# First four slots of an attention projection stage in another order: gate products one slot ahead, value products inside slots 2 to 4

## What was changed

In slots 0 to 3, which get a loop body of their own:

- The gate products of slot s+1 are issued in slot s, into banks 4 and 5 (`PS0`, `PS1`), which the attention uses only from slot 4 on; their exponentials, clamps and logarithms move with them.
- The eight value products of tile 0 leave the end of slot 3: three go into slot 2, three into slot 3 and two into slot 4, through banks 6 and 7, each with its copy on ScalarE.
- The first four row blocks of `x` are normalised into the still empty buffer of Wv, and transposed through banks 3 to 6 without waiting for one another. Later ones are squared in slot s (block s+4), before their normalisation at the end of the slot, and transposed in the middle of the next slot.
- The weight pieces arrive in another order (V 0 and V 1 ahead of Q 3 and K 3), the blocks of `x` between others of them, and the casts change engines: Q 1 to 3 go from VectorE to ScalarE, V 2 from VectorE to GpSimd, the K casts on GpSimd go behind the first K multiplication of a slot. The first cast, of G 0, is done in two halves.

The diff, cut to its core (left out are waits that follow from it and the deletion of a few branches):

```diff
     def xwcount(n):
...
+    def xnbuf(n):
+        return WV[:, n, :] if n < 4 else XN[n % 2][:, :]
+
+    def xbank(n):
+        return 3 + n if n < 4 else 3
+
+    def vbank(n):
+        return 6 + n % 2
+
     def xbuf(n):
...
     def xsem(n):
-        return ("d_xf0", "d_xf1", "d_xf23", "d_xf23", "d_xf0", "d_xf1", "d_xf23", "d_xf0")[n] if n < 8 else "d_xp%d" % (n % 2)
+        return ("d_xf0", "d_xf1", "d_xf23", "d_x2e", "d_xf0", "d_xf1", "d_xf23", "d_xf0")[n] if n < 8 else "d_xp%d" % (n % 2)
     def xcount(n):
-        return (16, 16, 32, 32, 32, 32, 48, 48)[n] if n < 8 else 16 * (n // 2 - 3)
-
-    WJOBS = tuple((m, b) for b in range(4) for m in ("G", "Q", "K")) + tuple(("V", b) for b in range(4))
+        return (16, 16, 16, 16, 32, 32, 32, 48)[n] if n < 8 else 16 * (n // 2 - 3)
+
+    WJOBS = (("G", 0), ("Q", 0), ("K", 0), ("G", 1), ("Q", 1), ("K", 1), ("G", 2), ("Q", 2), ("K", 2),
+             ("G", 3), ("V", 0), ("V", 1), ("Q", 3), ("K", 3), ("V", 2), ("V", 3))
     WDST = {"G": WG, "Q": WQ, "K": WK, "V": WV}
-    VCASTS = (("Q", 0), ("Q", 1), ("Q", 2), ("Q", 3), ("V", 2), ("V", 3))
-    SCASTS = (("G", 0),)
-    GCASTS = (("K", 0), ("G", 1), ("K", 1), ("G", 2), ("K", 2), ("G", 3), ("K", 3), ("V", 0), ("V", 1))
+    VCASTS = (("Q", 0), ("V", 3))
+    SCASTS = (("G", 0, 0), ("G", 0), ("Q", 1), ("Q", 2), ("Q", 3))
+    GCASTS = (("K", 0), ("G", 1), ("K", 1), ("G", 2), ("K", 2), ("G", 3), ("V", 0), ("V", 1), ("K", 3), ("V", 2))
     def wcast(m, b):
...
         def xtr(n):
             e.wait_ge(S["v_xn"] if n < NS else S["v_hn"], n % NS + 1)
-            if n > 0:
+            if n > 3:
                 e.wait_ge(S["v_ht"], min(n, NS))
...
             for kc in range(NKC):
-                i = e.transpose(PTB[:, kc * 128:(kc + 1) * 128], XN[n % 2][:, kc * 128:(kc + 1) * 128],
+                i = e.transpose(PKB[xbank(n)][:, kc * 128:(kc + 1) * 128], xnbuf(n)[:, kc * 128:(kc + 1) * 128],
                                 CN["ident"][:, :])
...
             def fproj(bank, wt, m, h, done):
                 if s < 4:
-                    e.wait_ge(*wcast(m, h // 2))
+                    if s == 0 and m == "G" and h == 0:
+                        e.wait_ge(S["s_cw"], 1)
+                    else:
+                        e.wait_ge(*wcast(m, h // 2))
                 for kc in range(NKC):
...
-            def vproj(bank, half, j=j):
-                if s == 3 and j == 0:
-                    e.wait_ge(*wcast("V", 2 * half))
-                    e.wait_ge(*wcast("V", 2 * half + 1))
+            def vproj(bank, half, j=j, ht=ht):
                 for kc in range(NKC):
...
                 i.then_inc(S["p_v"], 1)
+
+            def vfirst(n):
+                if n in (0, 4):
+                    e.wait_ge(*wcast("V", n // 2))
+                    e.wait_ge(*wcast("V", n // 2 + 1))
+                if n >= 2:
+                    e.wait_ge(S["s_v"], n - 1)
+                vproj(PK[vbank(n)], n // 4, n % 4, HT[0])
             def wout(bank, half):
...
             def scores(g):
                 e.wait_ge(S["g_q"], 8 * mt + 4 * g + 4)
+                if 2 * m + g == 0:
+                    e.wait_ge(S["s_u"], 8)
                 if 2 * m + g > 0:
...
+            if s < 4:
+                if s == 0:
+                    fproj(PS0, WG, "G", 0, "p_g")
+                    fproj(PS1, WG, "G", 1, "p_g")
+                e.wait_ge(S["s_k"], 2 * s)
+                fproj(P0, WQ, "Q", 2 * s, "p_q")
+                if s == 3:
+                    vfirst(3)
+                e.wait_ge(S["s_q"], 2 * s)
+                fproj(P1, WK, "K", 2 * s, "p_k")
+                ssq(2 * s)
+                e.wait_ge(S["s_k"], 2 * s + 1)
+                fproj(P1, WQ, "Q", 2 * s + 1, "p_q")
+                ssk(2 * s)
+                if s > 0:
+                    xtr(s + 3)
+                e.wait_ge(S["s_q"], 2 * s + 1)
+                fproj(P0, WK, "K", 2 * s + 1, "p_k")
+                if s < 3:
+                    e.wait_ge(S["s_u"], 2 * s + 1)
+                    fproj(PS0, WG, "G", 2 * s + 2, "p_g")
+                    e.wait_ge(S["s_u"], 2 * s + 2)
+                    fproj(PS1, WG, "G", 2 * s + 3, "p_g")
+                if s == 2:
+                    vfirst(0)
+                ssq(2 * s + 1)
+                if s == 2:
+                    vfirst(1)
+                ssk(2 * s + 1)
+                if s == 2:
+                    vfirst(2)
+                if s == 3:
+                    vfirst(4)
+                    xtr(7)
+                    vfirst(5)
+                continue
...
             if pj:
-                if s > 0:
-                    e.wait_ge(S["s_k"], 2 * s)
+                e.wait_ge(S["s_k"], 2 * s)
                 if w > 0:
                     e.wait_ge(S["v_x2"], 2 * w)
+                fproj(P0, WG, "G", 2 * j, "p_g")
                 if s == 4:
+                    vfirst(6)
+                    e.wait_ge(S["s_q"], 2 * s)
+                else:
                     e.wait_ge(S["s_v"], 2 * s)
-                fproj(P0, WG, "G", 2 * j, "p_g")
-                if s >= 4:
-                    e.wait_ge(S["s_v"], 2 * s)
-                elif s > 0:
-                    e.wait_ge(S["s_q"], 2 * s)
                 fproj(P1, WG, "G", 2 * j + 1, "p_g")
+                if s == 4:
+                    vfirst(7)
             if gl:
...
             if pj:
-                if s >= 4:
-                    e.wait_ge(S["s_q"], 2 * s + 2)
-                    vproj(P1, 0)
+                e.wait_ge(S["s_q"], 2 * s + 2)
+                vproj(P1, 0)
                 ssq(2 * s + 1)
...
                 inter(1, 1)
-            if s == 3:
-                for i in range(8):
-                    if i == 0:
-                        e.wait_ge(S["s_q"], 2 * s + 2)
-                    elif i == 1:
-                        e.wait_ge(S["s_k"], 2 * s + 2)
-                    else:
-                        e.wait_ge(S["s_v"], i - 1)
-                    vproj((P1, P0)[i % 2], i // 4, i % 4)
-            if s >= 4 and pj:
+            if pj:
                 e.wait_ge(S["s_v"], 2 * s + 1)
...
         def x2norm(n):
-            e.wait_ge(S["d_x2e"], 16 * (n + 1))
+            e.wait_ge(S["d_x2e"], 16 * (n + 2))
             e.tensor_scalar(HN[n % 2][:, :], HN[n % 2][:, :], ST[:, 32 + n:33 + n], 32.0,
...
         def xnorm(n):
             e.wait_ge(S["g_r"], n + 1)
-            if n >= 2:
+            if n >= 6:
                 e.wait_ge(S["p_x"], n - 1)
-            e.tensor_scalar(XN[n % 2][:, :], xbuf(n), ST[:, n:n + 1], 32.0,
+            e.tensor_scalar(xnbuf(n), xbuf(n), ST[:, n:n + 1], 32.0,
                             ALU.mult, ALU.mult).then_inc(S["v_xn"], 1)
         def hevict(n):
...
             e.tensor_tensor(HT[(n // 4) % 2][:, :, (n % 4) * 128:(n % 4 + 1) * 128],
-                            PTB[:, :].rearrange("p (c n) -> p c n", n=128),
+                            PKB[xbank(n)][:, :].rearrange("p (c n) -> p c n", n=128),
                             GA[:, :].rearrange("p c -> p c ()").broadcast_to([128, NKC, 128]),
...
         hevict(0)
+        hevict(1)
         xnorm(2)
-        hevict(1)
         xnorm(3)
...
             ka, kb, kc_ = early(s)
+            if s < 4:
+                if s == 0:
+                    umin(0)
+                    umin(1)
+                scan(2 * s)
+                scan(2 * s + 1)
+                dqk(2 * s)
+                if s < 3:
+                    umin(2 * s + 2)
+                    umin(2 * s + 3)
+                if s > 0:
+                    hevict(s + 3)
+                dqk(2 * s + 1)
+                if s == 3:
+                    vcast("V", 3)
+                xnorm(s + 4)
+                if s == 3:
+                    hevict(7)
+                continue
             if gl:
...
         def xsq(n):
             e.wait_ge(S[xsem(n)], xcount(n))
-            if n >= 2:
+            if n >= 6:
                 e.wait_ge(S["p_x"], n - 1)
-            e.activation(XN[n % 2][:, :], xbuf(n), AF.Square,
+            e.activation(xnbuf(n), xbuf(n), AF.Square,
                          accum_out=ST[:, n:n + 1]).then_inc(S["s_ss"], 1)
         def scast(m, b):
...
             e.wait_ge(sem, n)
-            e.copy(dst, src).then_inc(S["s_cw"], 1)
+            for c in ((slice(0, 128), slice(128, 256)) if (m, b) == ("G", 0) else (slice(0, 256),)):
+                e.copy(dst[:, :, c], src[:, :, c]).then_inc(S["s_cw"], 1)
...
                     e.wait_ge(S["v_scan"], h - 1)
-                e.activation(UF[h % 2][:, :], (P0, P1)[h % 2][:, :], AF.Exp, scale=-1.0).then_inc(S["s_u"], 1)
+                e.activation(UF[h % 2][:, :], ((PS0, PS1) if h < 8 else (P0, P1))[h % 2][:, :], AF.Exp, scale=-1.0).then_inc(S["s_u"], 1)
             def lnu(h):
...
-            def vcopy(half, j=j):
-                n = 4 * half + j if s == 3 else 8 * t + 2 * j + half
+            def vcopy(half):
+                n = 8 * t + 2 * j + half
```

(114 more changed lines are left out.)

## The computation

```python
h = rmsnorm(x, g_attn)
q = l2norm((h @ Wq).reshape(B, T, 16, 64))     # W*: [1024, 1024]
k = l2norm((h @ Wk).reshape(B, T, 16, 64))
v = (h @ Wv).reshape(B, T, 16, 64)
alpha = sigmoid(h @ Wg).reshape(B, T, 16, 64)
def step(S, inp):                              # scan over T
    a_t, k_t, v_t, q_t = inp
    S = a_t[..., None] * S + k_t[..., None] * v_t[..., None, :]
    return S, einsum('bhkv,bhk->bhv', S, q_t)
x = x + scan(step) @ Wo
x = x + (silu(rmsnorm(x, g_ffn) @ w1) * (rmsnorm(x, g_ffn) @ w2)) @ w3
...
```

## Where the time went without the edit

| | before |
|---|---|
| median of 3 runs | 2062.45 us |
| lowest to highest | 2062.19 to 2066.25 us |
| the profiled execution's own time | 2065.52 us |
| its span in the profile (slowest core, core 5) | 2064.0 us |
| spans of the eight cores | 2053.6 to 2064.0 us |
| TensorE busy | 1970.0 us (95% of the span) |
| VectorE busy | 1156.1 us (56%) |
| ScalarE busy | 837.2 us (41%) |
| GpSimd busy | 560.8 us (27%) |

### Profiler output for the unedited kernel

The page is one execution under the profiler, slowest core; times in us unless marked ns, Lnnn a source line. Parts: engine busy times, 40 slices in busy tenths (PEclk is TensorE's granted clock), DMA queues, the critical chain, the costliest instruction groups (busy, mean ns, idle before and its releaser), DMA issues.

```text
span 2064.0 us, 43732 instructions; the slowest of 8 cores (2053.6 to 2064.0 us)
## 1 busy us (share of the span) xinstructions
PE 1970.0 (95%) x14624; PEld 952.6 (46%) x14624; DVE 1156.1 (56%) x2045; ACT 837.2 (41%) x1519; POOL 560.8 (27%) x743
## 2 busy tenths in 40 slices
PE   5799999999999998999999999999999999899998
PEld 2244444444444444444444444444444444784333
DVE  4757777777787885343333334243333323676776
ACT  4656666666666551202112020201102010786776
POOL 3524444344433332100100000000000001455664
PEclk9999999999999999999999999999999999999999
DMA  9545766745521237390623517000010106436533
GB/s 259 156 65 70 94 93 91 92 68 88 88 60 37 63 110 197 125 144 26 78 62 49 96 19 112 25 23 31 23 41 13 41 2 209 151 116 183 164 136 123
DMA packets 97750, 187.03 MB, mean 91 GB/s; under 512 B 17776, under 2 KB 45552, under 8 KB 95696
## 3 DMA queue, kind: packets, MB, share of 16 engines
q0 software_dynamic: 37504, 74.46, 24.4%
q1 hardware_dynamic: 60032, 109.79, 16.6%
HBM read 192.25 MB, written 75.86 MB: 130 GB/s over the span
## 4 chain that ended last, share of the span: by engine, by line
PE 78%; DVE 8%; issue 5%; DMA 4%; ACT 3%; SPq 1%; DVEq 0%; POOL 0%; ACTq 0%; POOLq 0%
PE PK L570 14%; PE PK L576 14%; PE PK L648 11%; PE PK L334 10%; PE PK L771 5%; PE PK L343 5%; PE PK L353 4%; PE PK L715 3%; PE PK L753 3%; DMA XSL<-xsd 3%; DVE BF L874 2%; PE PK L699 2%; DVE AM L906 1%; PE PK L395 1%; DVE SS L921 1%
## 5 line engine op out<-in xcount | busy, mean ns | idle before, releaser
L1377 ACT ACTIVATE SL<-PK 128x512 bf16<-128x512 f32 (+1 forms) x176 | 105.1, 597 | 762.9 <-PE PK L570 737.0
L1034 DVE TENSOR_TENSOR UB<-SL,PK 128x512 bf16<-128x512 bf16 x168 | 115.3, 686 | 387.7 <-PE PK L576 386.1
L570 PE MATMUL PK<-H,W 128*128 128x512 bf16 x1344 | 317.7, 379 | 0.4 <-issue 0.4
L576 PE MATMUL PK<-H,W 128*128 128x512 bf16 x1344 | 317.5, 379 | 0.0
L648 PE MATMUL PK<-W,UB 128*128 128x512 bf16 x1344 | 298.2, 379 | 3.1 <-DVE ZB L1100 3.1
L576 PEld LDWEIGHTS PK<-H,W 128*128 128x128 bf16 x1344 | 131.5, 98 | 158.6
L648 PEld LDWEIGHTS PK<-W,UB 128*128 128x128 bf16 x1344 | 128.4, 98 | 159.8 <-issue 10.9
L570 PEld LDWEIGHTS PK<-H,W 128*128 128x128 bf16 x1344 | 127.9, 98 | 147.0 <-issue 3.4
L1536 POOL TENSOR_TENSOR QT<-QR,EQ 128x512 bf16<-128x512 bf16 x64 | 75.8, 1184 | 407.6 <-ACT EQ L1295 407.6
L334 PE MATMUL PK<-HT,WQ 128*128 128x512 bf16 x512 | 121.9, 381 | 8.2 <-ACT UF L1241 6.0
L353 PE MATMUL PK<-WO,OT 128*128 128x512 bf16 x512 | 122.8, 383 | 0.7 <-ACT QR L1259 0.6
(11 more groups left out here) (173 smaller groups left out, 3142.3 us busy)
## 6 DMA issues: line engine op xcount, KB each, us to landing
y<-OU SPq DMA_DIRECT2D x32, 512.0 KB, 3.4
w12d<-w POOLq DMA_DIRECT2D x10, 1024.0 KB, 16.3
W<-w12d POOLq DMA_DIRECT2D x5, 2048.0 KB, 11.7
x2d<-permreg SPq DMA_DIRECT2D x32, 256.0 KB, 2.1
xsd<-permreg SPq DMA_DIRECT2D x32, 256.0 KB, 2.5
XSL<-xsd SPq DMA_DIRECT2D x32, 256.0 KB, 3.0
f1d<-f POOLq DMA_DIRECT2D x4, 2048.0 KB, 24.3
f2d<-f POOLq DMA_DIRECT2D x4, 2048.0 KB, 43.4
```

The lines of the kernel that those rows point to most:

```text
L570: i = e.matmul(PK[b1][0:rows, :], W12[:, wslice(0, kc, mc)], H2[t % 2][:, kc, :], start=(kc == 0), stop=(kc == NKC - 1))
L576: i = e.matmul(PK[b2][0:rows, :], W12[:, wslice(1, kc, mc)], H2[t % 2][:, kc, :], start=(kc == 0), stop=(kc == NKC - 1))
L1034: e.tensor_tensor(UB[:, mc, :], SL[k % 2][:, :], PK[b2][:, :], ALU.mult).then_inc(S["v_u"], 1)
L1377: e.activation(SL[k % 2][0:rows, :], PK[w12bank(t, mc)[0]][0:rows, :], AF.Silu).then_inc(S["s_silu"], 1)
```

## On the chip

About level: a run takes 0.19% less time than it did.

The changed kernel takes 2060.51 us (median of 20 runs; lowest 2058.53), the kernel before 2063.53 us in the same series (20 runs, 2061.74 to 2068.69): ratio 0.9981, 95% interval 0.9974 to 0.9989, so 3 to 4 us or 0.19% faster. The prediction was 2039 us.

What follows compares the result with a forecast made beforehand. It took TensorE as the limit from slot 4 on, and slots 0 to 3 as a chain through TensorE, ScalarE and VectorE. Savings of 13.5, 8 and 2 us sum to 23.5, giving 2039 us, 8 times in 10 between 2029 and 2049.

Steps and rivals of the forecast that it cites:

- That the stage's savings reach the end whole: From slot 4 on TensorE is nearly always busy, so what slots 0 to 3 save should shorten the whole time fully.
- The value term: Six of eight value products go into idle TensorE time of slots 2 and 3, two into slot 4: 13.5 us saved.
- The slot term: Slots 1 to 3 come near their busiest engine's time, about 16, 17.5 and 16 us against 19.2 each: 8 us saved.
- The start term: Second slot, held by K 1's cast: one x block less queued before it, GpSimd's multiplications no longer behind it: 2 us saved.
- The rival: Transfers hold mid-order casts on ScalarE and GpSimd, 7.9 us in each of four slots: 32 us lost, about 2071 us; slower 0.03.

## Looking back

### Why the prediction was wrong

Starts of a slot below are those of its first Q product, as means of the eight cores, unless core 5 is named.

**The main cause.** The work that was to fill TensorE's idle time was not free there, and a third of it never stood there (two of six value products). The change won 7.2 us by the start of slot 2 and handed 4.6 us of it back within slot 2; slot 3 with the value tail, which was to lose 16.7 us, kept its length (35.5 us against 35.6). The moved value products and casts stand in the program orders of engines that close the loop of a slot. Moving two of these places, the cast of weight piece V 3 ahead of the last additions on VectorE and the casts of Q 1 to 3 from ScalarE to VectorE, brought the start of slot 4 from 119.3 to 110.9 us, and the ratio to the kernel before from 0.9981 (0.9974 to 0.9989) to 0.9939 (0.9919 to 0.9959; 2053.9 us, where the kernel before took 2066.4 in the same series). These two places account for 8.4 of the 20.8 us that were forecast and did not come (23.5 less 2.7). By the forecast's own terms the 20.8 us lie so: slot 1 began 4.4 us earlier than forecast, slot 1 took 2.4 us more, slot 2 6.3 us more, and slot 3 with the value tail 16.6 us more.

**That the stage's savings reach the end whole: right for the change.** The start of slot 4 moved by 2.7 us, the time by 3.0 us; with both places moved it was 11.1 us, and the time 0.61%, about 12.6 us. With products that nobody reads in the idle stretches it came 4.8 us earlier than before the change, but the time doesn't show it, and why stays open (ratio 1.000, 0.998 to 1.002).

**The value term, 13.5 us saved: this is the step that failed.** It said that six of the eight value products would lie in idle TensorE time of slots 2 and 3. I had misread the order: only four stand ahead of slot 3's last sum of squares; the fifth and sixth come behind it, so four remain in the tail. And the four in the slots were not free. With all eight put back behind slot 3 (and their weight casts at the old places) slot 2 took 20.6 us instead of 23.7, and the start of slot 4 came at 116.9 instead of 119.3 us: the spreading bought nothing. On core 5 the tail from slot 3's last sum of squares to slot 4's first Q product took 20.1 us with four value products (101.30 to 121.44) and 21.4 us before with eight (101.54 to 122.94). Of it 4.55 us were the wait for the cast of V 3, which stood on VectorE behind the additions to `LQ` and `LK`, and these behind ScalarE. With that cast alone put ahead, slot 4 began 3.1 us earlier. The fifth value product ran at the lower of TensorE's two clock levels behind the idle time: 3.57 us, against 1.89. The term was also too large by itself: six products are 10.5 us at 1.75 us each, and it counted 3 us more of the old tail (two slow first products, 5.30 us for both, and waits of 0.40 and 0.60 us) as gone with them, without a reason.

**The slot term, 16, 17.5 and 16 us for slots 1 to 3, 8 us saved: wrong.** Slots 1 and 2 took 18.1 and 23.7 us. I had taken a slot to be as long as the busy time of its fullest engine, and that engine to be ScalarE. The profile shows why it is longer:

- In slots 0 to 3 TensorE waits for ScalarE's logarithm of the squared norms (`LQ`) before the last sum of squares, 3.51 us at the end of slot 1, where that logarithm stands behind the square of `x`, a cast, two exponentials for Q and K and two for the gates. With the Q casts back on VectorE slot 1 took 16.2 us, 1.9 less, as long as one cast takes (1.88). The estimate of 1.9 us for a cast on ScalarE was right; that it would fit into idle time was not.
- In slot 2 the cast of Q 3 stands directly ahead of slot 3's first Q product, which waited 2.18 us for it. With the Q casts on VectorE that wait was gone and slot 2 took 22.8 us, 0.9 less, as other waits took its place (1.71 us for a K cast of GpSimd, 1.40 us for ScalarE).
- In slot 2 GpSimd casts V 0 and V 1 (4.21 us), and VectorE's instructions beside it stretch: not ScalarE but VectorE was the fullest engine there, 21.96 of 23.79 us on core 5 (ScalarE 17.52). With these casts cut to a few columns slot 2 took 22.1 us.
- Slot 3's own gate products stood ahead of its first Q product before the change, so taking them out shortens nothing behind that point: from its first Q product to its last sum of squares core 5 took 17.0 us, 14.1 before. One value product more, a first Q product of 3.50 us instead of 1.89 and the wait of 4.19 us for `LQ` are in it.

The busy times of PE, PEld, DVE, ACT and POOL in slot 2 of the changed kernel, core 5:

```profile
60.51:84.30 23.79, 19.08 (x86) 8.13 (x85) 21.96 (x26) 17.52 (x31) 17.48 (x12) 0.93 0.78 198
```

The Trainium skill's page "PSUM — Partial Sum Buffer", section "Engine vs sequencer instructions", says that the queues of ScalarE, VectorE and GpSimd are strict FIFO. The trace agrees: the cast of V 3 ran at 103.43 us, directly behind the addition, though VectorE had stood idle for 2.90 us just before those additions.

**The start term, 2 us saved: right in direction, too small.** It was 6.4 us at slot 1. I had tied it first to the transfer of piece K 1, whose cast on core 5 began only 0.4 us earlier (42.48 instead of 42.86), now behind a multiplication and not behind its transfer. The other half of its reason, that GpSimd's multiplications would no longer stand behind that cast, is the larger part by the trace, though no run tests it alone: before, the K product that needs the cast started at 51.89, 7 us after the cast had ended, since ScalarE waited 4.32 us for those multiplications ahead of the gates' exponentials; now it starts at 45.10. From the kernel before:

```profile
45.96 0.63 ACT L1295 ACTIVATE EQ<-LQ 128x512 bf16<-128x512 f32 x1 [4.32 <-POOL QT L1536]
...
51.89 2.88 PE L334 MATMUL PK<-HT,WK 128*128 128x512 bf16 x8
```

**The rival, transfers holding the casts in the middle of the orders: did not happen.** Behind the first slot no cast in these slots waited for its transfer; what held TensorE were casts waiting for their turn. The clock as the cause is also out as the main one: with products that nobody reads in the idle stretches, the granted clock of 100 to 120 us rose from 0.74 to 0.96 and slot 4 began only 2.1 us earlier.

**Open.** With both places moved, slot 2 still takes 23.1 us and on core 5 TensorE still waits 4.20 us for the logarithm in slot 3. The square of `x` stands ahead of it on ScalarE; moving it was not tried, and what of slot 2's length belongs to the value products and their copies was not measured alone: with the value part undone slot 2 is 3.1 us shorter, with the two casts cut short 1.6. The part of the 20.8 us beyond the 8.4 is placed in slots and tail by the marks, and no run takes it back.

### What to carry to other kernels

A stage in which the engines wait for one another in turn is a loop through several in-order queues. It gets shorter by taking time off the engine that closes the loop, and work placed in that engine's order can cost its full length though the engine looks idle on average: in slot 1 one cast of 1.88 us on ScalarE, busy 14.3 of 18.1 us, made 1.9 us of slot. The same move in slot 2 was worth 0.9 us, since another engine closed the loop then. When work is moved into gaps, list for each piece the instruction that stands ahead of it on its own engine, and what that one waits for: the two faults here (a cast behind an addition, three casts on the closing engine) can be read from the order alone. And count by name which pieces really stand inside the gap.

### What the runs showed of the hardware

- VectorE's instructions stretch while GpSimd casts, as if they stood until the cast is over: in slot 1 of the changed kernel GpSimd cast from 49.35 to 51.23 us, and a VectorE instruction on 128x8 elements that otherwise takes about 0.15 us lasted from 49.41 to 51.26 (the two lines below). The sum of gates went from 1.22 to 2.91 us beside the cast of V 1, ending 1.08 us after it (74.62 and 73.54), and was back at 1.26 us with that cast cut short. The Trainium skill's page "SBUF — State Buffer", section "Who interferes with whom", calls the port pair of the two an exclusive lock, held for a whole instruction, and has VectorE instructions with two SBUF inputs contend with a GpSimd instruction that reads SBUF; the trace agrees for the sum of gates, which reads two inputs and ended 1.08 us behind the cast, near its own 1.22 us. The 128x8 instruction reads one input and stood as long as the cast all the same.
- A cast of 128x2048 elements from float32 to bfloat16 took 1.22 us on VectorE undisturbed (2.17 beside GpSimd), 1.88 us on ScalarE and 1.88 to 2.77 us on GpSimd.

```profile
49.35 1.88 POOL L1588 CAST WG<-FS 128x2048 bf16<-128x2048 f32 x1
...
49.41 1.85 DVE L932 TENSOR_SCALAR R<-BF 128x8 f32<-128x8 f32 x1
```
